# Normalising on ScalarE and another order of work in the K stage of an attention and feed-forward block

**Trace summary.** The page is one execution under the profiler, slowest core; times in us unless marked ns, Lnnn a source line. Parts: engine busy times, 40 slices in busy tenths (PEclk is TensorE's granted clock), DMA queues, the critical chain, the costliest instruction groups (busy, mean ns, idle before and its releaser), DMA issues.

```text
span 465.2 us, 5797 instructions
## 1 busy us (share of the span) xinstructions
PE 433.8 (93%) x2070; PEld 199.7 (43%) x2078; DVE 257.8 (55%) x435; ACT 205.3 (44%) x386; POOL 176.1 (38%) x206
## 2 busy tenths in 40 slices
PE   2879888699998999999999999999999999999995
PEld 1334334244454444444444444444444444444442
DVE  5887788877789797946345401343640134355116
ACT  4655765553677755944235341014435111353410
POOL 2598898777553333706200072120006413000400
PEclk9989999799999999999999999999999999999999
DMA  7952017022022222021400000140000005000002
GB/s 249 332 203 55 24 50 243 2 92 90 1 92 91 92 91 84 8 90 53 130 1 0 0 1 0 35 147 1 0 2 0 0 1 182 1 0 0 1 0 90
DMA packets 15436, 29.48 MB, mean 63 GB/s; under 512 B 1712, under 2 KB 1712, under 8 KB 15408
## 3 DMA queue, kind: packets, MB, share of 16 engines
q1 hardware_dynamic: 15408, 29.12, 19.1%
HBM read 24.92 MB, written 4.19 MB: 63 GB/s over the span
## 4 chain that ended last, share of the span: by engine, by line
PE 79%; DVE 8%; ACT 6%; issue 4%; POOL 2%; DMA 1%; SPq 0%; DVEq 0%; ACTq 0%; POOLq 0%
PE ring_b L1117 32%; PE ring_a L1117 29%; PE ring_b L1187 8%; PE ring_b L1186 8%; DVE msum L818 2%; DVE work L834 1%; DMA raw<-w_qk_t 1%; DVE bn L705 1%; ACT fu L578 1%; ACT yy L547 1%; ACT xt_lo L528 1%; ACT xt_hi L527 1%; DVE wg L826 1%; DVE wu L826 1%; ACT wd L563 1%
## 5 line engine op out<-in xcount | busy, mean ns | idle before, releaser
L610 ACT ACTIVATE work<-ring_a,ngs 128x512 f32<-128x512 f32 x48 | 33.0, 687 | 112.5 <-PE ring_a L1117 112.5
L1117 PE MATMUL ring_b<-xt_hi,wu 128*128 128x512 f16 x192 | 72.8, 379 | 0.6 <-DVE wu L826 0.6
L1187 PE MATMUL ring_b<-wd,fu 128*128 128x512 bf16 x192 | 72.8, 379 | 0.4
L1117 PE MATMUL ring_b<-xt_lo,wu 128*128 128x512 f16 x192 | 72.8, 379 | 0.0
L1117 PE MATMUL ring_a<-xt_lo,wg 128*128 128x512 f16 x192 | 72.8, 379 | 0.0
L1117 PE MATMUL ring_a<-xt_hi,wg 128*128 128x512 f16 x192 | 72.8, 379 | 0.0
L1186 PE MATMUL ring_b<-wd,fu 128*128 128x512 bf16 x184 | 69.7, 379 | 0.9 <-ACT wd L563 0.9
L923 DVE TENSOR_TENSOR fu<-work,fu 128x512 f16<-128x512 f32 x36 | 24.9, 692 | 63.8 <-ACT fu L616 63.8
L1117 PE MATMUL ring_b<-fu 128*128 128x512 f16 x192 | 48.1, 404 | 3.4 <-DVE ring_b L860 3.4
L958 DVE TENSOR_TENSOR raw<-ring_b,ds_row 128x512 f32<-128x512 f32 x16 | 10.9, 690 | 70.3 <-PE ring_b L1187 70.2
L466 POOL TENSOR_TENSOR qtmp<-x_in,cosf 128x512 f32<-128x512 f32 x4 | 5.6, 1390 | 97.1 <-ACT x_in L589 97.1
(11 more groups left out here) (132 smaller groups left out, 778.5 us busy)
## 6 DMA issues: line engine op xcount, KB each, us to landing
x_in<-x SPq DMA_DIRECT2D x16, 256.0 KB, 3.2
raw<-x SPq DMA_DIRECT2D x16, 256.0 KB, 2.7
out<-yy SPq DMA_DIRECT2D x16, 256.0 KB, 2.1
raw<-gate_w SPq DMA_DIRECT2D x3, 1024.0 KB, 5.2
raw<-up_w SPq DMA_DIRECT2D x3, 1024.0 KB, 5.3
raw<-down_w SPq DMA_DIRECT2D x3, 1024.0 KB, 5.2
raw<-w_qk_t SPq DMA_DIRECT2D x4, 256.0 KB, 5.2
raw<-w_qk_t SPq DMA_DIRECT2D x1, 1024.0 KB, 6.1
```

The lines of the kernel that those rows point to most:

```text
L610: nc.scalar.activation(silu_g[:, n % 2, :], ring_a[a % NA][:, :], ACT.Silu, scale=ngs[:, i:i + 1])\
L1117: last = pe.matmul(dst, lhs, rhs, start=start and n == 0, stop=stop and n == len(terms) - 1)
L1187: last = pe.matmul(dst[:, :], fu_lo[:, i, c:c + P], wd[:, i, :], start=False, stop=(i == IB - 1))
```

**Old kernel.**

- time, median of 3 runs: 467.96 us (467.59 to 468.15)
- profiled execution: 467.03 us
- its span: 465.2 us
- mean granted TensorE clock: 0.989 of full
- PE busy: 433.8 us (93%)
- DVE busy: 257.8 us (55%)
- ACT busy: 205.3 us (44%)
- POOL busy: 176.1 us (38%)

**Task.**

```python
xn = layernorm(x)
Q, K, V = split(xn @ W_in.T + b_in, 3)            # each [2, 1024, 512]
Q, K = rope(Q, 256), rope(K, 256)
A = sum over tokens of (K / max(norm(K), 1e-12)) * V
s = (A * Q) @ W_out.T + b_out + xn
qm = lambda a, w, scale: (a @ fp8(w)) * scale     # gate_w, up_w [512, 1536], down_w [1536, 512]
g = silu(qm(silu(qm(xn, gate_w, gate_s)) * qm(xn, up_w, up_s), down_w, down_s))
out = x + s * g
```

**Change tried.** Layer normalisation of a tile, one VectorE pass before, becomes two ScalarE passes with a bias (`shift`, the mean times the reciprocal deviation, negated, now made by GpSimd for each tile) and a scale: one writes the high float16 part, one overwrites x. VectorE makes all the low parts; before, GpSimd made every second one from tile 4 on. GpSimd rotates K without a power function between, which moves to `norm_k` behind it. The K weight is loaded ahead of the second x tile, and ScalarE and VectorE take alternate quarters of it for its sum of squares. `quantise` does two blocks in one instruction where it may. VectorE's order in a tile is new, the first V product moves to the end of tile 10, and the Q weight is split in four steps instead of two. The lists that spread the rounding are changed.

```diff
-ROUND_K = [0] * 4 + [1] * 8 + [0] * 4
-ROUND_POST = [5]
-ROUND_GU = [2, 2, 2] + [1] * 9
-ROUND_Q = [1] * KC
+ROUND_K = [0] * 2 + [1] * 8 + [0] * 6
+ROUND_POST = [4]
+ROUND_GU = [2, 2, 2, 2, 0, 2, 2, 0, 2, 0, 0, 2]
+ROUND_Q = [0, 2, 0, 2]
-UP_K = [0] * 3 + [1] * 8 + [0] * 4 + [1]
-UP_POST = [2, 1, 1, 2]
-UP_GU = [2, 2] + [1] * 10
+UP_K = [0] + [1] * 8 + [0] * 6 + [1]
+UP_POST = [2, 2, 1, 1]
+UP_GU = [2, 2, 1, 1, 2, 1, 1, 1, 0, 1, 0, 1]
...
             load_x(0)
-            load_x(1)
             for k in range(KC):
                 sp.dma_start(raw[:, 0, k, :], raw_source(("k", 0))[:, k, :]).then_inc(k_landed[k], 16)
+            load_x(1)
...
# GpSimd
                 pool.tensor_tensor(rstd[:, t:t + 1], veps[:, t:t + 1], mhalf[:, 0:1], ALU.pow).then_inc(rstd_ready, 1)
-            def xn_low(t):
-                pool.wait_ge(xn_ready, t + 1)
-                pool.wait_ge(xn_hi_ready, t + 1)
-                pool.tensor_tensor(xn_hl[:, t % NX, 1, :], x_in[:, t % TPC, :], xn_hl[:, t % NX, 0, :], ALU.subtract)\
-                    .then_inc(xn_lo_by_pool, 1)
+                pool.wait_ge(rstd_ready, t + 1)
+                pool.tensor_scalar(shift[:, t:t + 1], mv[:, t, 0:1], rstd[:, t:t + 1], -1.0, ALU.mult, ALU.mult)\
+                    .then_inc(shift_ready, 1)
+
+            def norm_k(t):
+                pool.wait_ge(ksq_ready, t + 1)
+                n = done(pool.tensor_tensor(krn[:, t:t + 1], ksq[:, t:t + 1], mhalf[:, 0:1], ALU.pow))
+                pool.wait_ge(pool_done, n)
+                pool.tensor_scalar(krn[:, t:t + 1], krn[:, t:t + 1], 1e12, KHAT_UP, ALU.min, ALU.mult)\
+                    .then_inc(krn_ready, 1)
...
                 rotate_k(t)
+                norm_k(t)
...
# ScalarE
             def xn_high(t):
-                act.wait_ge(xn_ready, t + 1)
+                act.wait_ge(shift_ready, t + 1)
+                act.wait_ge(stats_ready, t + 1)
...
-                nc.scalar.activation(xn_hl[:, t % NX, 0, :], x_in[:, t % TPC, :], ACT.Copy).then_inc(xn_hi_ready, 1)
+                nc.scalar.activation(xn_hl[:, t % NX, 0, :], x_in[:, t % TPC, :], ACT.Identity,
+                                     bias=shift[:, t:t + 1], scale=rstd[:, t:t + 1]).then_inc(xn_hi_ready, 1)
+
+            def normalise(t):
+                act.wait_ge(xn_hi_ready, t + 1)
+                nc.scalar.activation(x_in[:, t % TPC, :], x_in[:, t % TPC, :], ACT.Identity,
+                                     bias=shift[:, t:t + 1], scale=rstd[:, t:t + 1]).then_inc(xn_ready, 1)
...
                 if t + LAG < NT:
                     xn_high(t + LAG)
+                    normalise(t + LAG)
                 square_k(t)
...
-                if 5 <= t < 5 + KC:
-                    sum_squares("q", t - 5)
-                if t in (11, 12):
-                    weight_high("q", 2 * (t - 11), 2 * (t - 10))
+                if 3 <= t < 3 + KC:
+                    sum_squares("q", t - 3)
+                if 10 <= t < 10 + KC:
+                    weight_high("q", t - 10, t - 9)
...
# VectorE
-            def normalise(t):
-                dve.wait_ge(rstd_ready, t + 1)
-                dve.wait_ge(stats_ready, t + 1)
-                dve.tensor_scalar(x_in[:, t % TPC, :], x_in[:, t % TPC, :], mv[:, t, 0:1], rstd[:, t:t + 1],
-                                  ALU.subtract, ALU.mult).then_inc(xn_ready, 1)
...
             for t in range(NT):
-                if t == TPB + LAG:
-                    take_gram(0)
+                take_k(t)
                 if t + TPC < NT:
                     statistics(t + TPC)
                 if t + LAG < NT:
-                    normalise(t + LAG)
-                take_k(t)
-                if t:
-                    add_k(t - 1)
-                if t + LAG < NT and not low_by_pool(t + LAG):
                     xn_low(t + LAG)
+                quantise(blocks_of(ROUND, t))
                 if t:
                     k_low(t - 1)
-                quantise(blocks_of(ROUND, t))
-                if t == 4:
+                    add_k(t - 1)
+                if t == TPB + LAG - 1:
+                    take_gram(0)
+                if t == 5:
                     row_scales()
...
# TensorE: the second tile's transposes move into the first K product
+                    if t == 0 and k == 2:
+                        transposes(1)
...
             sum_partitions("k")
-            transposes(1)
```

More of the change, by code:

```diff
@@ L50 @@
 LAG = 3
-ROUND_K = [0] * 4 + [1] * 8 + [0] * 4
-ROUND_POST = [5]
-ROUND_GU = [2, 2, 2] + [1] * 9
-ROUND_Q = [1] * KC
+ROUND_K = [0] * 2 + [1] * 8 + [0] * 6
+ROUND_POST = [4]
+ROUND_GU = [2, 2, 2, 2, 0, 2, 2, 0, 2, 0, 0, 2]
+ROUND_Q = [0, 2, 0, 2]
 ROUND_END = [4]
 ROUND = ROUND_K + ROUND_POST + ROUND_GU + ROUND_Q + ROUND_END
-UP_K = [0] * 3 + [1] * 8 + [0] * 4 + [1]
-UP_POST = [2, 1, 1, 2]
-UP_GU = [2, 2] + [1] * 10
+UP_K = [0] + [1] * 8 + [0] * 6 + [1]
+UP_POST = [2, 2, 1, 1]
+UP_GU = [2, 2, 1, 1, 2, 1, 1, 1, 0, 1, 0, 1]
 UP_Q = [1] * KC
-UP_END = [3]
+UP_END = [4]
 UP = UP_K + UP_POST + UP_GU + UP_Q + UP_END
@@ L213, in build @@
         xn_lo_ready = sem("xn_lo_ready")
-        xn_lo_by_pool = sem("xn_lo_by_pool")
         turned = sem("turned")
@@ L276, in col_of @@
             return n if n < BQ_COL else n + 1
-        def low_by_pool(t):
-            return t >= TPC and t % 2 == 1
         def wait_xn_low(eng, t):
[L284 to L287, removed]
+            eng.wait_ge(xn_lo_ready, t + 1)
         def squares_place(key):
@@ L445, in rotate_k @@
                 pool.wait_ge(ksq_ready, t + 1)
-                m = done(pool.tensor_tensor(krn[:, t:t + 1], ksq[:, t:t + 1], mhalf[:, 0:1], ALU.pow))
                 pool.wait_ge(pool_done, n)
@@ L449, in rotate_k @@
                 pool.tensor_tensor(k[:, 1, :], rot[:, 0, 1, :], rot[:, 1, 0, :], ALU.add).then_inc(k_rotated, 1)
-                pool.wait_ge(pool_done, m)
-                pool.tensor_scalar(krn[:, t:t + 1], krn[:, t:t + 1], 1e12, KHAT_UP, ALU.min, ALU.mult)\
-                    .then_inc(krn_ready, 1)
             def rotate_q(j):
@@ L499, in _ @@
                     rsqrt_var(t + TPC)
-                if t + LAG < NT and low_by_pool(t + LAG):
-                    xn_low(t + LAG)
                 rotate_k(t)
+                norm_k(t)
             rotate_q(0)
@@ L633, in shift_x @@
                     wait_converted(act, ("o", 0))
-                    act.wait_ge(shift_ready, 1)
+                    act.wait_ge(shift_ready, NT)
                 if t >= TPC:
@@ L642, in silu_down @@
                 nc.scalar.activation(gg[:, t % TPC, :], gg[:, t % TPC, :], ACT.Silu, scale=-1.0).then_inc(g_ready, 1)
+            sum_squares("k", 0)
             xn_high(0)
-            sum_squares("k", 0)
-            sum_squares("k", 1)
-            xn_high(1)
+            normalise(0)
+            sum_squares("k", 2)
             evacuate_turned(0)
             weight_high("k")
+            xn_high(1)
+            normalise(1)
+            xn_high(2)
+            normalise(2)
             evacuate_turned(1)
-            xn_high(2)
             for t in range(NT):
@@ L753, in piece_scale @@
                 root_power(r)
-                then(dve.tensor_scalar(scl[:, c:c + 1], r[:, 0:1], ROOT_OFFSET, 2.0 ** 15, ALU.mult, ALU.mult))
-                dve.reciprocal(inv[:, c:c + 1], scl[:, c:c + 1]).then_inc(scale_ready, 1)
+                dve.tensor_scalar(scl[:, c:c + 1], r[:, 0:1], ROOT_OFFSET, 2.0 ** 15, ALU.mult, ALU.mult)\
+                    .then_inc(scale_ready, 1)
+                dve.wait_ge(scale_ready, SPLIT.index(kind) + 1)
+                then(dve.reciprocal(inv[:, c:c + 1], scl[:, c:c + 1]))
             def weight_low(kind, k0=0, k1=KC):
@@ L800, in ffn_scale, with quantised @@
                     .then_inc(ffn_scale_ready, 1)
-            def quantised(key, k):
+            def quantised(key, k, width):
                 kind, n = key
                 if kind == "d":
-                    return wd[:, n * KC + k, :]
-                return (wg if kind == "g" else wu)[:, k, n * D:(n + 1) * D]
+                    return wd[:, n * KC + k:n * KC + k + width, :]
+                return (wg if kind == "g" else wu)[:, k:k + width, n * D:(n + 1) * D]
             def quantise(blocks):
[L810 to L827, removed]
@@ new lines, in quantise @@
+                n = blocks.start
+                while n < blocks.stop:
+                    width = 2 if n % 2 == 0 and n + 1 < blocks.stop else 1
+                    key, k, end = QUANT[n // KC], n % KC, n + width
+                    big = magic[:, n % NMAGIC:n % NMAGIC + width, :]
+                    added = msum[:, n % 2:n % 2 + width, :]
+                    wait_raw(dve, key, k)
+                    dve.wait_ge(scaled_up, end)
+                    if n:
+                        dve.wait_ge(rounded, n)
+                    then(dve.scalar_tensor_tensor(added, big, MAGIC_MIN, raw_of(key)[:, k:k + width, :], ALU.max,
+                                                  ALU.add))
```

(49 more changed lines are left out.)

**Effect.** Faster: a run takes 0.81% less time than it did.

| | before | after |
|---|---|---|
| time, median | 467.77 us (466.41 to 468.15, 4 runs) | 463.24 us (462.59 to 464.96, 4 runs) |
| ratio | | 0.9919, 95% interval 0.9898 to 0.9940 |
| profiled execution, its span | 467.03 us, 465.2 us | 464.96 us, 463.1 us |
| DVE / ACT / POOL busy | 257.8 / 205.3 / 176.1 us | 249.5 / 220.4 / 178.6 us |

The kernel is faster by 0.8% by the ratio and by 4.5 us by the medians, where 12.5 us were forecast; 463.24 us lies outside the range of 449 to 462 us. The profiled execution of the changed kernel is the slowest of its four, so the two traces lie only 2.1 us apart (465.2 and 463.1 us of span). They are compared for places, the medians for sizes; where the other 2.4 us between the medians come from no trace shows.

What follows compares the result with a forecast made beforehand. TensorE was taken to bound the kernel, with waits and slow clock to win in the K stage. Savings of 5 us (tiles), 3 (V product), 3 (first tiles) and 1.5 (clock) sum to 12.5 us: 455.5 us, between 449 and 462.

Steps and rivals of the forecast that it cites:

- the sign: Whole kernel: the change makes it faster, chance 0.89; the same 0.04, slower 0.07.
- The bound: K stage, sixteen token tiles: TensorE needs 99.5 of 119.2 us; only the other 19.7 us can be won there.
- the price of a K tile: K tiles, 6.82 us each where TensorE needs 5.63: some 0.6 us saved on eight tiles, 5 us.
- The V product: Ahead of tile 11 it holds TensorE 3.4 us; taken at the end of tile 10, it saves 3 us.
- The earlier start: First five K tiles: earlier K weight and GpSimd's unhindered rotation save 3 us.
- less time at the lower clock: First five K tiles, where TensorE's start is slow: a saving of 1.5 us.
- the added pass: ScalarE's normalising: one more pass over x, priced as the present one, 0.63 us.
- The strongest way to a slower kernel: K tiles: ScalarE, 0.63 us longer on 13 tiles, sets the tile; 4 us later, about 472 us; slower 0.07.
- pairs in the rounding: Rounding two blocks at once, and the feed-forward stages where TensorE is full, should give nothing.

**Why the prediction was right in the sign and wrong in the size.**

The forecast was 455.5 us, 12.5 us less than before, with a range of 449 to 462 us; the kernel went from 467.77 to 463.24 us.

**The bound was right for the kernel before; what would bind next was left out.** The forecast said that TensorE fills 99.5 of the K stage's 119.2 us, that the other 19.7 us are all that can be won, and that VectorE and ScalarE, passing work to and fro, set the tile. Before the change the trace bears this out: from 39.8 to 88 us the chain of work that ended last goes to and fro between VectorE and ScalarE, and no work of GpSimd is on it. One tile of it, from one take of a K product to the next, with short pieces left out (start us, us, what):

```profile
61.02 0.76 DVE work L834
...
62.34 0.19 ACT square L570
62.52 0.48 ACT xt_hi L527
63.01 0.49 ACT xt_lo L528
63.49 0.62 ACT fu L578
...
64.81 0.69 DVE msum L818
65.60 0.75 DVE wg L826
66.36 0.61 DVE bn L705
...
67.54 0.76 DVE work L834
```

The step that failed is the price of a K tile: the forecast took 0.6 us off eight tiles, 5 us, and 3 us off the first five, without asking how far a tile can fall until GpSimd's list stops it. GpSimd was busy for 42.19 of the 48 us between 32 and 80 us before the change, and for 42.74 us after.

**The main cause of the small gain is that after the change GpSimd's list sets the K tiles up to the first V product, at 6.4 us, and the change left that list about as long.** It took every second low part off GpSimd from tile 4 on (1.49 us each, mean) and put the bias of every tile on it (0.57 us each, and a wait for its input). The time from one of GpSimd's rotations to the next, us a tile, from one trace of each kernel:

| kernel | 2nd to 5th rotation | 5th to 10th rotation | time, median |
|---|---|---|---|
| before | 5.58 | 6.95 | 467.77 |
| after | 6.40 | 6.43 | 463.24 |
| after, bias of each tile left out | 5.70 | 6.11 | 460.39 |
| after, every second low part on GpSimd | 7.06 | 6.75 | 467.11 |
| after, rounding in the K stage spread as before | 5.76 | 6.54 | 462.61 |

In the later tiles, which VectorE and ScalarE had set, the change won 0.5 us a tile, 2.6 us in all, near what the forecast took for a tile. In the first tiles GpSimd had been faster, and there the change lost 0.8 us a tile, 2.5 us in all. Over the eight tiles 0.1 us is left of the 5 us, in these two traces. With the bias left out, most of the loss in the first tiles was gone, the later tiles fell to 6.11 us, and the kernel took 460.39 us, inside the range forecast. With VectorE's list shorter by 0.4 us a tile, or ScalarE's by 0.3 us, the kernel took 464.64 and 466.24 us, no less than the change. Before the change GpSimd also waited for VectorE's statistics, 3.8 us between 32 and 80 us; after it 1.3 us.

**Part of GpSimd's time is the other engines' doing.** The same multiplication of the rotation took 1.16 us where it started while VectorE added K to its sum (39.15 to 39.90 us, two inputs in SBUF), and 0.73 us on the mean between 96 and 112 us. The Trainium skill says in "SBUF — State Buffer", section "Who interferes with whom", that a VectorE instruction with two SBUF inputs contends with a GpSimd instruction that reads SBUF; the trace agrees, with 1.16 against 0.73 us. With the K stage's rounding on VectorE and ScalarE put back by two tiles, and GpSimd's list as it was, GpSimd's second and third tile lasted 5.23 and 5.50 us instead of 6.10 and 6.42, without a wait for another engine in either kernel. So about 0.9 us of a tile went with what the other engines did beside it; which of their instructions it was isn't shown.

**The V product didn't move.** The forecast took 3 us for a V product "at the end of tile 10" instead of ahead of tile 11. In VectorE's list, which is worked off in order, these are one and the same place: nothing stands between. The wait for it went from 3.4 to 2.8 us, and it released TensorE at 86.60 instead of 87.99 us, 1.4 us sooner.

**The earlier start was lost at once.** The forecast took 3 us for the first five tiles, for the earlier K weight and for a rotation that GpSimd does without the power function between, and 1.5 us for less time at the lower clock. The first K product did start 1.5 us sooner (12.35 against 13.85 us), but the second at 18.91 instead of 18.76 us: the transposes of the second tile, which had stood ahead of the first product, now stood in it. GpSimd's rotations came later, not sooner, the first at 21.40 instead of 19.41 us and the fifth at 46.01 instead of 40.69 us. VectorE's new order puts a tile's take ahead of the next statistics, and GpSimd, whose first rotation stands behind these in its list, waited 2.92 us for them. With the old order in that one tile it started at 19.81 us and the V product came 1.45 us sooner, but the kernel took 464.08 us: TensorE's next twelve matmuls took 5.28 instead of 4.19 us, at a granted clock of 0.50 from 84 to 88 us in both kernels, and then 0.71 against 0.81 from 88 to 92 us. Of less time at the lower clock the change itself shows 0.9 us, at this place: before it these twelve matmuls took 5.10 us.

**ScalarE's passes were priced too low, and the time didn't show it.** The forecast priced the added pass at 0.63 us, like the one that was there. Each of the two took 0.80 to 0.81 us. The rows of one size, 128x512, show a step for each operand that is a column: 0.630 us for the old pass with none, 0.722 us for the rounding of K with a scale, 0.803 and 0.813 us for the new passes with a scale and a bias. The Trainium skill gives, in "ScalarE: Activation LUTs", section "What ACT_TABLE_LOAD costs", about 93 ns for each such operand; the trace agrees, with 92 ns for the first and 81 to 91 ns for the second. The strongest way to a slower kernel in the forecast, ScalarE setting the tile, did not come: with three quarters of one pass left out the kernel was no faster. Its price of 4 us doesn't follow from its own figures, which give 8.2 us (0.63 us on 13 tiles).

**What was right.** The sign; that VectorE and ScalarE set the later K tiles before the change; that the gain can come from the K stage alone; and that pairs in the rounding give nothing to the feed-forward stages, where the token sums and the first down product both came 2.4 us sooner.

**What stays open.** The traces are 2.1 us apart and the medians 4.5 us; if the other 2.4 us lay in the eight tiles, the gain there would be 0.3 us a tile and not 0.01. Which of the edits to VectorE's and ScalarE's lists shortened the later tiles wasn't isolated. It is not the rounding that ends two tiles sooner: with the old lists of the K stage's rounding the kernel took 462.61 us. The loss in the first tiles is small both without the bias and without the earlier rounding, and how the two share it is open. It is also open why the kernel with the shorter ScalarE pass was slower than the change.

**What to carry to other kernels.**

When several engines pass tiles in a ring, ask of each how long its own list is for one tile, the small 128x1 instructions and their waits included, and compare it with the pace. What a change takes off the engines on the chain pays only until the next engine's list is as long as the tile, so a change that takes work off two engines and puts one small instruction on the third is priced by the third. An average over a stage can hide a loss in its first tiles behind a gain in its later ones; look at both. And when an entry "moves" between the end of one step and the start of the next, read the list as the engine works it off, since it may not have moved at all.

**What the runs showed of the hardware that was not expected.**

A bias of one column, 128x1, cost GpSimd 0.57 us on the mean between 32 and 80 us (single ones from 0.26 to 0.86 us), and leaving it out made the tile 0.46 us and the kernel about 3 us shorter. The reported times of single GpSimd instructions vary with what the other engines do beside them: the power function for the norm of K took 1.00 us in the second and third tile of the change and 0.55 us with the rounding put back by two tiles. So the spacing of one instruction from tile to tile was the measure used. What a wait costs TensorE isn't told by its length: around the first V product the way from one product sum to the next took 7.07 us (86.60 to 93.67) after a wait of 2.76 us, 8.16 us (85.15 to 93.31) after one of 3.16 us, and 8.21 us (86.98 to 95.19) after one of 2.59 us in the kernel with the shorter ScalarE pass, against 5.63 us at the full clock.
